# Finer groups in the state prefix, another load order, and FFN scaling two pieces ahead, in an attention + FFN layer on 8 cores

## The chip, the cores and the metric

One Trainium2 chip, all 8 of its cores. Each core runs the same program on its own part of the data and exchanges nothing with the others. A core has five engines that run at once and wait for each other by semaphores: TensorE (PE), VectorE (DVE), ScalarE (ACT), GpSimd (POOL), and SyncE (SP), which only issues DMAs here. The metric is the device time in microseconds (us) of the slowest core.

## The reference

One layer in float32 on x of 2 x 2048 x 512, in two residual halves:

```python
x = x + attn(layernorm(x), wq, wk, wv, wo)
x = x + ffn(layernorm(x), 4-bit up and down weights with scales, biases, two LoRA pairs)
# attn: 16 query heads in 4 groups, each group shares a key/value head of width 128; rotary embedding;
# linear attention with decay, head h has its own rate lam[h] = 2^(-(h+1)/2):
scores = (q_i . k_j) * exp(-lam * (i - j))          # i >= j, no softmax
kv     = exp(-lam * 64) * kv + (k * k_dec)^T v      # the state, carried over chunks of the sequence
# ffn: y = relu(x @ ((w_up_q - 7.5) * s_up) + b_up + x @ a @ b), then the same with the down weights
```

## The kernel before, in words

A core owns one quarter (512 tokens, 4 chunks of 128) of one batch's sequence. To have the state at the start of its quarter without asking another core, it recomputes keys, values and state of all tokens before it: a window of 16 chunks, where chunks 0 to 11 are the **prefix** (`PRE_CHUNKS` = 12) and 12 to 15 its own.

Every float32 product is made from three single-pass products. Each operand is split into a high part (a rounding cast, ACT) and a low part (full minus high, on DVE or POOL), and `split_product` (lines 191 to 196) does low x high, high x low, high x high. So each tensor that PE reads passes PE -> ACT (high) -> DVE or POOL (low) -> PE.

**One prefix chunk n**: tokens are normalised (statistics on DVE, lines 913 and 916; scale and shift in `norm_scale`, on DVE or, for the pairs named in `LN_ON_POOL`, on POOL, lines 1489 to 1495; applied by ACT, line 1250), transposed by PE (`transpose_x`, line 623) and split (line 1272 ACT, line 966 DVE). PE makes keys and values by 12 products each (`keys`, `values`). DVE rotates the keys (lines 990 to 992), POOL adds the rotated half (`add_keys`, line 1501), ACT and DVE split them (lines 1277 and 1000). ACT copies the values out (line 1287), POOL multiplies them by each head's decay (`decay_values`, line 1519), ACT and DVE split the result (lines 1294 and 1005), and PE adds key^T times decayed value to the state sums, which stay in PSUM (`state_sums`).

Heads with a fast decay contribute nothing from far back. Groups 2 and 3 (heads 8 to 15, the long memory) are alive in all chunks, group 1 partly, group 0 only near the end (`first_live`). The groups go in two `HALVES`, (2, 3) and (0, 1): one cast and one subtraction over up to 1024 columns each.

**Order.** The order on each engine is written out by hand: each engine is a queue that runs strictly in that order, and a wait holds all that stands behind it. The first three chunks are written one by one, then loops run over n. In PE's loop the order is keys(n), transposes of chunk n + 1, values(n), state_sums(n - 1). On POOL, `add_keys(n)` for 2 < n <= 12 waits until DVE has made the first half's low part of chunk n - 1. ACT's `normalize(4)` stands behind `high_keys(2)`.

**Loads** are issued by SP in one order: tokens of chunk 0, key weights, tokens of chunk 1, value weights 4 and 5, rotary tables of the first 4 chunks, value weights 6 and 7, tokens of chunks 2 and 3 in one load, decay tables, chunks 4 and 5, the other tables, late weights, chunks 6 and 7.

**FFN** (from 274 us). 32 steps of PE (`STEPS`), and 32 weight pieces, made 6 steps ahead (`FFN_AHEAD`): from piece 6 on, DVE multiplies the integers by the scales (`whole_weight`, line 1083), then adds the LoRA product that PE left in one of two banks (line 1087). PE's product for piece j (lines 769 and 772) waits until piece j - 2 has been added. The integers come into 4 staging buffers, which that multiplication frees.

## Time and profile before

| what | us |
|---|---|
| median of 3 runs | 366.99 (366.89 to 408.24) |
| the profiled execution, its own time | 367.93 |
| its span, slowest core (the cores: 364.5 to 366.1) | 366.1 |
| PE busy | 353.5 (97%) |
| POOL busy | 252.9 |
| DVE busy | 269.0 |
| ACT busy | 187.2 |

The span runs from the first to the last instruction; 1.8 us of the run's time lie around it. A matmul record holds its pipelined latency too, so records overlap, and PE counts as busy in gaps up to about 0.16 us longer than its work.

### The profile page before, as it was taken

How to read it: one execution, taken by the hardware profiler on the slowest of the kernel's cores; microseconds unless marked ns; L12 is line 12 of the kernel's file. 1: busy time of each engine (PE TensorE's matmuls, PEld its weight loads, DVE VectorE, ACT ScalarE, POOL GpSimd, SP SyncE). 2: the span in 40 equal slices, each digit the busy share in tenths (PEclk: the TensorE clock that was granted, in tenths of full speed). 3: DMA queues.
4: the chain of work that ended last, by engine and by line, in shares of the span. 5: the costliest groups of instructions: out<-in, count | busy, mean ns of one | idle time of the engine just before them, and what ended most of it. 6: DMA issues, size and time to landing. Idle time of an engine off the chain costs nothing.

```text
span 366.1 us, 5190 instructions; the slowest of 8 cores (364.5 to 366.1 us)
## 1 busy us (share of the span) xinstructions
PE 353.5 (97%) x1744; PEld 298.5 (82%) x1744; DVE 269.0 (73%) x450; ACT 187.2 (51%) x320; POOL 252.9 (69%) x206
## 2 busy tenths in 40 slices
PE   7898999999999999999999999999999999999995
PEld 5687888888778878888888888888898888888884
DVE  5888768877879993987566466536969997889812
ACT  4555646556567866867545564454655324231310
POOL 1456867788888874966643765564368999999950
PEclk9999999999999999989999999999999999999999
DMA  7994000001000440742053434499537899798503
GB/s 178 288 326 150 2 2 0 0 2 57 2 1 0 81 121 0 195 152 65 23 144 88 115 57 88 135 184 210 105 74 155 186 246 180 188 157 196 59 0 115
DMA packets 23641, 39.60 MB, mean 108 GB/s; under 512 B 3136, under 2 KB 5952, under 8 KB 23616
## 3 DMA queue, kind: packets, MB, share of 16 engines
q1 hardware_dynamic: 23616, 39.28, 45.2%
q8 instruction: 14, 0.23, 0.3%
q14 instruction: 11, 0.09, 0.1%
HBM read 38.22 MB, written 1.05 MB: 107 GB/s over the span
## 4 chain that ended last, share of the span: by engine, by line
PE 80%; DVE 7%; POOL 5%; issue 2%; DMA 2%; ACT 2%; SPq 1%; DVEq 0%; POOLq 0%
PE bank_st L194 13%; PE bank_st L196 13%; PE bank_st L195 13%; PE bank_tr L719 4%; PE bank_k L194 4%; PE bank_k L196 4%; PE bank_k L195 4%; PE bank_v L196 3%; PE bank_v L194 3%; PE bank_v L195 3%; PE bank_tr L194 3%; PE bank_tr L195 3%; PE bank_tr L196 3%; POOL arena L1519 2%; DMA arena<-in_x 2%
## 5 line engine op out<-in xcount | busy, mean ns | idle before, releaser
L1482 POOL TENSOR_TENSOR w_ring_r<-w_ring,w_ring_r 128x512 fp32r<-128x512 f32 (+1 forms) x67 | 91.1, 1373 | 39.4 <-ACT w_ring_r L1259 39.0
L1519 POOL TENSOR_TENSOR arena<-arena,k_decay 128x512 f32<-128x512 f32 (+3 forms) x52 | 54.4, 1072 | 11.3 <-PE bank_st L196 10.5
L1259 ACT CAST w_ring_r<-w_ring 128x512 fp32r<-128x512 f32 (+1 forms) x71 | 41.9, 607 | 39.1 <-DVE w_ring L1087 36.9
L1083 DVE SCALAR_TENSOR_TENSOR w_ring<-arena,w_ring 128x512 f32<-128x512 int32 x26 | 36.1, 1389 | 0.0
L1294 ACT CAST arena_r<-arena 128x1024 fp32r<-128x1024 f32 (+6 forms) x30 | 25.7, 869 | 17.8 <-POOL arena L1519 17.8
L194 PE MATMUL bank_st<-xt_own_r,w_ring_r 128*128 128x512 f32 (+1 forms) x96 | 34.5, 359 | 0.0
L195 PE MATMUL bank_st<-xt_own_r,w_ring_r 128*128 128x512 f32 (+1 forms) x96 | 34.2, 356 | 0.0
L196 PE MATMUL bank_st<-xt_own_r,w_ring_r 128*128 128x512 f32 (+1 forms) x96 | 34.1, 356 | 0.0
L1005 DVE TENSOR_TENSOR arena_r<-arena,arena_r 128x1024 fp32r<-128x1024 f32 (+6 forms) x30 | 32.8, 1118 | 0.8 <-ACT arena_r L1294 0.7
L1501 POOL TENSOR_TENSOR arena<-arena,rot 128x384 f32<-128x384 f32 (+1 forms) x16 | 22.6, 1415 | 13.2 <-DVE arena_r L1005 12.7
L1533 POOL TENSOR_TENSOR rot<-rot,arena 128x512 f32<-128x512 f32 x16 | 20.7, 1295 | 13.9 <-ACT rot L1311 13.9
L1552 POOL TENSOR_TENSOR kt_own_r<-kt_own,kt_own_r 128x512 fp32r<-128x512 f32 x16 | 25.1, 1572 | 3.7 <-DVE kt_own_r L1098 3.6
L1060 DVE TENSOR_TENSOR bank_tr<-bank_tr,arena 128x512 f32<-128x512 f32 x16 | 11.2, 697 | 22.3 <-PE bank_tr L196 22.3
L194 PE MATMUL bank_st<-w_ring_r,arena_r 128*128 128x512 f32 (+1 forms) x68 | 26.5, 389 | 0.0
L196 PE MATMUL bank_st<-w_ring_r,arena_r 128*128 128x512 f32 (+1 forms) x68 | 26.3, 386 | 0.0
L195 PE MATMUL bank_st<-w_ring_r,arena_r 128*128 128x512 f32 (+1 forms) x68 | 26.2, 386 | 0.0
L1539 POOL TENSOR_TENSOR states_r<-states,states_r 16x512 fp32r<-16x512 f32 x10 | 13.6, 1365 | 17.3 <-ACT states_r L1335 16.9
L194 PE MATMUL bank_st<-arena_r 128*128 128x512 f32 (+3 forms) x52 | 20.4, 392 | 3.4 <-DVE arena_r L1005 1.8
L1098 DVE CAST kt_own_r<-kt_own 128x512 fp32r<-128x512 f32 x16 | 13.2, 826 | 13.9 <-ACT kt_own L1361 13.9
L1000 DVE TENSOR_TENSOR arena_r<-arena,arena_r 128x384 fp32r<-128x384 f32 (+1 forms) x15 | 14.3, 951 | 10.4 <-ACT arena_r L1277 10.4
L194 PEld LDWEIGHTS bank_st<-xt_own_r,w_ring_r 128*128 128x128 f32 x96 | 18.2, 190 | 2.9 <-issue 0.3
L196 PEld LDWEIGHTS bank_st<-xt_own_r,w_ring_r 128*128 128x128 f32 x96 | 18.2, 190 | 2.5
(175 smaller groups left out, 1016.0 us busy)
## 6 DMA issues: line engine op xcount, KB each, us to landing
w_ring<-in_w_attn SPq DMA_DIRECT2D x32, 256.0 KB, 4.5
arena<-in_w_ffn SPq DMA_DIRECT2D x32, 256.0 KB, 5.5
w_ring<-in_w_scale SPq DMA_DIRECT2D x64, 128.0 KB, 5.5
arena<-in_x SPq DMA_DIRECT2D x5, 512.0 KB, 9.3
states<-in_lora SPq DMA_DIRECT2D x10, 256.0 KB, 4.5
w_ring<-in_w_attn SPq DMA_DIRECT2D x8, 192.0 KB, 6.4
x_own<-in_x SPq DMA_DIRECT2D x2, 512.0 KB, 10.0
arena<-in_c_q_decay SPq DMA_DIRECT2D x4, 256.0 KB, 5.1
```

Of the source, the lines that this page charges most:

```text
L194: pe.matmul(out, ll, rh, start=first, stop=False, **how)
L195: pe.matmul(out, lh, rl, start=False, stop=False, **how)
L196: return pe.matmul(out, lh, rh, start=False, stop=last, **how)
L1005: dve.tensor_tensor(lo, full, hi.bitcast(F32), ALU.subtract).then_inc(vd_lo_ready, 1)
L1083: dve.scalar_tensor_tensor(w_full(p), stage[u % STAGES].bitcast(I32), CENTER, w_full(p), ALU.subtract, ALU.mult)\
L1259: act.copy(w_hi(p)[:, cols], w_full(p)[:, cols]).then_inc(w_hi_ready, 1)
L1294: act.copy(hi, full).then_inc(vd_hi_ready, 1)
L1482: pool.tensor_tensor(lo, full, hi.bitcast(F32), ALU.subtract).then_inc(w_lo_pool, 1)
L1501: pool.tensor_tensor(k, k, rot_b(n)[:, c0:W], ALU.add).then_inc(k_added, 1)
L1519: ins = pool.tensor_tensor(dst[:, heads, :], v, dec, ALU.mult)
L1533: pool.tensor_tensor(rot_b(hh), rot_b(hh), sin, ALU.mult).then_inc(q_rotated, 1)
L1552: pool.tensor_tensor(lo, full, hi.bitcast(F32), ALU.subtract).then_inc(h_lo_ready, 1)
```

## The change

In the prefix, groups 2 and 3 are decayed, split and waited for one at a time (`PREFIX_UNITS`), three units a chunk in place of two; the counts of the semaphores follow. POOL no longer waits ahead of `add_keys`. Chunks 2 and 3 are loaded and normalised singly. The first rotary tables hold 2 chunks and are loaded behind all value weights. The orders of ACT, DVE and PE are rewritten around this. In the FFN, the scaling goes two pieces ahead of the addition.

```diff
-X_GROUPS = 1 + CHUNKS // 2
-LN_GROUPS = ((0,), (1,)) + tuple((n, n + 1) for n in range(2, CHUNKS, 2)) + ...
-LN_ON_POOL = (3, 4, 5)
+X_GROUPS = 2 + CHUNKS // 2
+LN_GROUPS = ((0,), (1,), (2,), (3,)) + tuple((n, n + 1) for n in range(4, CHUNKS, 2)) + ...
+LN_ON_POOL = (4, 5, 6)
+PREFIX_UNITS = ((2,), (3,), (0, 1))
+SCALE_AHEAD = 2
-    LOW_ON_DVE = (0, 1, 4, 5, 7)
+    LOW_ON_DVE = (0, 1, 3, 6, 7)
+    def units(n):
+        return PREFIX_UNITS if n < PRE_CHUNKS else HALVES
...
@@ SP: loads
         for p in range(KT, 2 * KT):
             load_piece(p)
-            if p == KT + 1:
-                load_tok_tables(0)
+        load_tok_tables(0)
         load_x(2)
...
         load_x(4)
+        load_x(5)
@@ PE
+        values(2)
         transpose_x(3)
-        values(2)
         state_sums(1)
@@ DVE, from the first tokens on
         low_of_transposed(("x", 0))
+        low_weight(3)
         statistics(1)
         norm_scale(1)
-        low_weight(4)
-        low_weight(5)
-        rotate_keys(0)
+        low_weight(6)
         low_weight(7)
         low_of_transposed(("x", 1))
+        rotate_keys(0)
         statistics(2)
         norm_scale(2)
         low_keys(0)
         low_decayed(0, 0)
+        low_decayed(0, 1)
         low_of_transposed(("x", 2))
+        low_decayed(0, 2)
+        statistics(3)
         rotate_keys(1)
-        low_decayed(0, 1)
-        statistics(3)
+        norm_scale(3)
+        low_decayed(1, 0)
+        low_decayed(1, 1)
+        low_keys(1)
         rotate_keys(2)
-        low_decayed(1, 0)
-        low_keys(1)
+        low_decayed(1, 2)
         low_of_transposed(("x", 3))
-        low_decayed(1, 1)
+        statistics(4)
         low_keys(2)
-        statistics(4)
+        statistics(5)
         for n in range(3, PRE_CHUNKS + 1):
+            low_decayed(n - 1, 0)
+            low_decayed(n - 1, 1)
             rotate_keys(n)
-            for u in range(2):
-                low_decayed(n - 1, u)
+            low_decayed(n - 1, 2)
             low_of_transposed(("x", n + 1))
...
-            low_keys(n)
...
+            low_keys(n)
@@ DVE, FFN
+        for i in range(POOL_TILES, FFN_AHEAD + SCALE_AHEAD):
+            scale_weight(i)
         for i, (side, m) in enumerate(STEPS):
             if side == "up":
                 high_hidden(m)
             if i + FFN_AHEAD < len(FFN_PIECES):
                 whole_weight(i + FFN_AHEAD)
+            if i + FFN_AHEAD + SCALE_AHEAD < len(FFN_PIECES):
+                scale_weight(i + FFN_AHEAD + SCALE_AHEAD)
@@ ACT
+        high_weight(4)
         root(1)
-        high_weight(4)
         high_weight(5)
+        high_weight(6)
         normalize(1)
-        high_weight(6)
...
         high_keys(2)
         normalize(4)
@@ POOL
-        pool.wait_ge(ln_ready, 2)
...
         add_keys(0)
-        for u in range(2):
-            decay_values(0, u)
+        for i in range(3):
+            decay_values(0, i)
         decay_values(1, 0)
+        decay_values(1, 1)
         add_keys(1)
-        decay_values(1, 1)
-        norm_scale(3)
+        decay_values(1, 2)
+        norm_scale(4)
         for n in range(2, CHUNKS):
-            if 2 < n <= PRE_CHUNKS:
-                pool.wait_ge(vd_lo_ready, 2 * (n - 1) + 1)
             add_keys(n)
```

## Rows read from the trace of the kernel before

**Rows 1.** The page, part 1: busy us, share of span, instructions.

```profile
PE 353.5 (97%) x1744; PEld 298.5 (82%) x1744; DVE 269.0 (73%) x450; ACT 187.2 (51%) x320; POOL 252.9 (69%) x206
```

**Rows 2.** What PE waited for: us in total, times, longest.

```profile
PE bank_st L194 <- DVE arena_r L1005: 1.8, 4, 0.9
...
PE bank_v L194 <- DVE w_ring_r L955: 1.5, 1, 1.5
PE bank_st L194 <- DVE arena_r L1000: 1.3, 1, 1.3
...
PE bank_v L769 <- DVE w_ring L1087: 0.8, 1, 0.8
...
PE bank_tr L632 <- POOL arena L1501: 0.3, 1, 0.3
```

**Rows 3.** Stretch view: us; busy (count) of PE, PEld, DVE, ACT, POOL; clock, DMA.

```profile
152.00:156.00 4.00, 4.00 (x17) 3.33 (x16) 3.56 (x7) 2.85 (x6) 3.21 (x4) 0.81 0.88 220
```

**Rows 4.** Timeline of PE: start, us, instruction, [idle before, releaser].

```profile
1.52 4.56 PE L831 MATMUL bank_st<-rot 128*128 128x256 f32 x12 [1.52 <-DVE ln_zero L1105]
...
7.36 1.89 PE L831 MATMUL bank_st<-rot 128*128 128x256 f32 x8
...
13.35 0.45 PE L194 MATMUL bank_v<-w_ring_r,arena_r 128*128 128x384 f32 x1 [1.48 <-DVE w_ring_r L955]
...
29.65 0.50 PE L194 MATMUL bank_st<-arena_r 128*128 128x512 f32 x1 [1.26 <-DVE arena_r L1000]
```

**Rows 5.** DMA issued at 4.0 us (to landing), and DVE's splits of weights 4, 5.

```profile
w_ring<-in_w_attn SPq DMA_DIRECT2D x1, 192.0 KB, 6.6
```

```profile
12.74 1.02 DVE L955 TENSOR_TENSOR w_ring_r<-w_ring,w_ring_r 128x384 fp32r<-128x384 f32 x2
```

**Rows 6.** Timelines of DVE, POOL, ACT and PE: the road of chunk 4's tokens.

```profile
24.69 1.27 DVE L913 BATCH_NORM_STATS2 ln_stats<-arena 128x6 f32<-128x512 f32 x2
26.00 0.25 DVE L916 BATCH_NORM_AGGREGATE ln_mv<-ln_stats 128x2 f32<-128x6 f32 x2
...
29.51 0.68 DVE L966 TENSOR_TENSOR arena_r<-bank_tr,arena_r 128x512 fp32r<-128x512 f32 x1
...
41.80 0.19 POOL L1489 TENSOR_TENSOR ln_ve<-ln_mv,ln_eps 128x2 f32<-128x2 f32 x1
...
43.84 1.02 POOL L1501 TENSOR_TENSOR arena<-arena,rot 128x384 f32<-128x384 f32 x1
...
30.66 0.51 ACT L1277 CAST arena_r<-arena 128x384 fp32r<-128x384 f32 x1 [1.75 <-POOL arena L1501]
31.08 0.81 ACT L1250 ACTIVATE arena<-arena,ln_nmr,ln_rstd 128x512 f32<-128x512 f32 x1
...
33.59 0.60 PE L623 MATMUL bank_tr<-ident,arena 128*128 128x128 f32 x4
```

**Rows 7.** SP's issue of the load of chunks 6, 7, and its landing.

```profile
12.11 3.79 SPq L538 DMA_DIRECT2D arena<-in_x  x1
```

```profile
arena<-in_x SPq DMA_DIRECT2D x1, 512.0 KB, 11.9
```

**Rows 8.** Timelines of DVE and POOL: splits of decayed values, an addition of keys.

```profile
27.90 1.23 DVE L1005 TENSOR_TENSOR arena_r<-arena,arena_r 128x1024 fp32r<-128x1024 f32 x1 [0.69 <-ACT arena_r L1294]
...
95.45 3.06 DVE L1005 TENSOR_TENSOR arena_r<-arena,arena_r 128x1024 fp32r<-128x1024 f32 x2
```

```profile
97.45 2.20 POOL L1501 TENSOR_TENSOR arena<-arena,rot 128x512 f32<-128x512 f32 x1 [1.16 <-DVE arena_r L1005]
```

**Rows 9.** Timeline of DVE at the start of the FFN.

```profile
275.04 0.43 DVE L1098 CAST kt_own_r<-kt_own 128x512 fp32r<-128x512 f32 x1 [1.97 <-ACT kt_own L1361]
...
277.44 1.77 DVE L1083 SCALAR_TENSOR_TENSOR w_ring<-arena,w_ring 128x512 f32<-128x512 int32 x1
279.24 0.69 DVE L1087 TENSOR_TENSOR w_ring<-bank_v,w_ring 128x512 f32<-128x512 f32 x1
```

More of the change, by code:

```diff
@@ L50 @@
 LN_CHUNKS = CHUNKS + OWN_CHUNKS
[L51 to L56 removed]
+X_GROUPS = 2 + CHUNKS // 2
+LN_GROUPS = ((0,), (1,), (2,), (3,)) + tuple((n, n + 1) for n in range(4, CHUNKS, 2)) + tuple((n,) for n in range(CHUNKS, LN_CHUNKS))
+LN_ON_POOL = (4, 5, 6)
 LN_STEPS = [(kind, i) for i in range(len(LN_GROUPS)) for kind in ("statistics", "scale")
@@ L568, in _ @@
         sp.dma_start(b_up, dram["b_up"]).then_inc(ffn_tables_loaded, 16)
-        for i in range(5, ln_group_of(PRE_CHUNKS)):
+        for i in range(6, ln_group_of(PRE_CHUNKS)):
             load_x(i)
```

109 lines of the change are left out of this document (63 added, 46 removed).

## The prediction, made before the changed kernel ran

> **What bounds the kernel now.** The page comes first: PE is busy 353.5 of 366.1 us [rows 1], so all that this change can win is time in which PE stands, since it takes no product away. The table of PE's waits says where it stands: 1.8 us in four waits for low parts of decayed values, 1.5 for a value weight, 1.3 for low keys, 0.3 for an added key of the own chunks, all ahead of 110 us, and 0.8 for a LoRA-added weight at the start of the FFN [rows 2]. That is 5.7 us. PE's records overlap (0.39 us of record at 0.23 us of pace), so each stand costs some 0.15 us more than its idle says: 9 stands, 1.3 us. **7 us is the ceiling**, 1.9% of the span. The clock is the other loss: over 152 to 156 us, and with small changes from 151 to 167, the granted clock is 0.81 of the higher level of 2.4 GHz, while PE had been busy without a gap [rows 3]. The change does not touch that stretch, and I leave it as it is.
>
> **The first chunks.** PE's value product at 13.35 stood 1.5 us for weight 4 [rows 4], because DVE splits it at 12.74 behind the statistics of chunk 1 [rows 5], though the weight lands at 4.0 + 6.6 = 10.6 [rows 5]. Now ACT casts it ahead of `root(1)` (0.5, the 384-column cast in rows 6), POOL splits it (1.0, as its 384-column addition in rows 6): ready at 12.1. PE starts 1.1 us earlier, waits 0.4 for weight 5, the next on POOL, and begins keys(1) about 0.85 earlier. The tables now land behind weights 6 and 7: those come some 0.8 us earlier for 256 KB less ahead of them, the tables as much later, near 13; they are first needed by `rotate_keys(0)`, now moved behind the transposed split of chunk 1, at 15.6. That move costs the gain again: POOL's addition of keys 0 ends at 17.5 and only then come the decays of chunk 0, at the same time as before. So the first sums begin at 21.6, before at 21.8.
>
> **The single groups.** From here the split units pay. After the first sums POOL decays group 2 while PE still sums group 3. Low keys 1 are ready at 27.95 (behind two 512-column subtractions, by half of 1.23 each [rows 8]), PE passes its 1.3 us stand [rows 2, 4] and starts the sums of chunk 1 at 28.15, before 29.65, and keys(3) at 29.9. **At this point the kernel is 1.5 us ahead.** The price of a split cast or subtraction is one more start-up, under 0.2 us, 12 times on ACT and on DVE; it lies beside PE, ACT is busy half of the time and DVE three quarters [rows 1]. Uncovered it would be at most 12 x 0.2 on each.
>
> **The order gap at chunk 4.** Here something is late next. The statistics of chunks 4 and 5 stood on DVE at 24.69, well ahead of the split of chunk 3's transposed tokens at 29.51 [rows 6]. In the new order they stand behind that split. What waits for them is long: POOL's `norm_scale(4)`, with `add_keys(2)` and the decays of chunk 2 queued behind it on POOL; ACT's `high_keys(2)` waits for that addition, and `normalize(4)` stands behind it on ACT; and PE's transposes of chunk 4 stand behind keys(3). By the rows: the split ends at 29.8; statistics and aggregates 1.5 (24.69 to 26.2) give 31.35; POOL's four small operations 2.1 (41.80 to 43.84) give 33.5; the addition 1.0 gives 34.5; ACT's cast 0.5 and the normalisation 0.8 give 35.8 [rows 6]. PE has begun keys(3) at 29.9 and is through at 32.0. It stands 3.9 us and transposes at 35.9, before at 33.59: **2.3 us behind**, the whole lead spent and more. The tokens of these chunks move back in the load order, behind 1.28 MB of tables and late weights. Their place is the one that chunks 6 and 7 had, with 512 KB less ahead of them: those landed at 12.1 + 11.9 = 24.0 [rows 7], ahead of the need at 29.8, so the load adds nothing. DVE stands too, in front of low keys 2, until 35, and then owes the statistics of chunks 6, 7: it gives the low decayed values of chunk 2 at 38.1, PE wants them at 38.4.
>
> **The loop over n.** From chunk 3 on the new DVE order takes the low decayed values of groups 2 and 3 ahead of the rotation, and the low keys behind the statistics. Counted from the start of keys(n): POOL decays group 2 from 1 us before it, DVE has both low parts at about 2.7, rotation to 3.7, group 1 to 4.0; PE asks for the sums at 4.5 to 6.3. So the waits for low decayed values (1.8) and for the added key (0.3) should go [rows 2], with 0.15 for each of the five: **2.9 us back**. After the prefix the kernel is 2.3 - 2.9 = 0.6 us ahead.
>
> A rule is to be weighed here. DVE's subtraction of 1024 columns took 1.23 alone, but two took 3.06 where POOL worked beside them; POOL's addition took 2.20 at 97.45 against 1.02 elsewhere (with 384 columns) [rows 6, 8]. POOL's dropped wait kept just these apart. Freed, `add_keys` lies beside the group 1 part and the transposed split: I take 0.6 us more for each on DVE, 9 times, not on PE's path while the 3 us of slack above hold. The Trainium skill, in "SBUF — State Buffer", "Who interferes with whom", calls the port pair of the two engines an exclusive lock, so one side stands for the other's whole instruction. By it DVE would lose a whole addition, 9 times, and the slack would still cover it; the trace agrees (3.06 is about the two subtractions and POOL's work of 1 us).
>
> **The FFN.** PE's stand of 0.8 at 280.07 waits for the addition of piece 7, at 279.24, which stood behind its own scaling of 1.77 [rows 2, 9]. DVE idles 1.97 us ahead of 275.04 [rows 9]; pieces 6 and 7 are now scaled there, so piece 7 is added at about 278.5 to 279.1, in time: 0.8 + 0.15, **1.0 us**. The bounds are 0 (another scaling of 1.77, of piece 8, now stands ahead) and 1.0. In the steady part PE does not wait in the trace, so nothing is to be won. A piece is now scaled two steps (6 us) and some 2 us of DVE's work after its slot is freed; its load takes 5.5 and the issue 1. That fits by about 1.5 us and costs nothing; if it misses, DVE stands, and four steps of ready weights cover it.
>
> **The sum**: 0.6 + 1.0 = 1.6 us faster than the profiled execution: 366.1 - 1.6 = 364.5 of span. Its own time is 367.93, but the median of the runs shown is 366.99; taken off the median it is **365.4**.
>
> **The rivals.**
> *A, no order gap* (0.17). If POOL and ACT pass chunk 4 in time, the lead of 1.5 stays and the later waits go too: 1.5 + 2.9 + 1.0 = 5.4, which gives 361.6. For it: the waits of rows 2 are all addressed. Against: three queues hang on statistics that stand behind a split which PE also waits for, so the gap doesn't depend on when the stage begins.
> *B, the waits come back* (0.2). The collisions on the shared port and DVE's lateness after chunk 4 keep half of the loop's waits: 1.5 less, about 366.9, no change. For it: 1.77, 2.20 and 3.06 [rows 8, 9]. Against: DVE's quarter of idle time.
> *C, slower, by the clock* (0.15). PE's stand of 3.9 us at 32 us is longer than any behind the first product in the trace (1.5), and the chip may grant PE the lower level of 1.2 GHz for what follows. The kernel's own start has the price: 12 warm-up records took 4.56 us, later 8 took 1.89 [rows 4], 0.38 against 0.24, so 1.7 us lost; and if values(3) and the sums of chunk 2, 3.9 us of PE, ran at half speed, 3.9. It decides once the stand is long enough to lower the clock; with it the time is 365.4 + 1.7 to 3.9 = 367.1 to 369.3, that is 0.1 to 2.3 slower than the median. The Trainium skill, in "TensorE: Matmul & The Clock Gate", "HAM oscillation — how this bites in real kernels", says that waits between bursts of matmuls throttle the clock again; no row here shows a fall after a stand.
> *D, the fall at 151 us moves or lengthens*, 16 us at 0.81 being 3 us (0.05).
>
> **How the numbers follow.** The forecast has 0.43. Its own range is 364.4 to 366.4 (the FFN's bounds and 1 us on the gap). The range takes in B and C up to its price at the middle and half of A's way: 362.5 to 368.2. 2% of the median, about what can be told from no change, is 7.3 us. A gain of that size is above the ceiling of 7 us, and a loss needs C and D together: faster 0.03, within 0.94, slower 0.03.
>
> **What will show it.** PE's waits: the one for weight 4 gone or under 0.5; a single stand of 3 to 5 us ahead of the transposes near 32 to 36, released by ACT's normalisation, and POOL idle ahead of its small operations until DVE's aggregates; no waits for low decayed values after 45 us; no wait at the ninth LoRA product; a granted clock of 1.00 from 32 to 50 us (C: near 0.5). I am wrong if the transposes of chunk 4 run before 34 us, if the waits for low decayed values are there after chunk 5, or if FFN steps wait for loads.

## The result, and the profile after

The changed kernel takes **371.12 us** (median of 4 runs, 370.51 to 371.93), the kernel before 366.89 beside it: ratio 1.0117, interval [1.0089, 1.0145]. It is 4.2 us slower, where 1.6 faster was forecast, and above the range. Ratios leave out the executions in which one die ran slower as a whole; where a median below would hold such runs, the one without them is given.

What TensorE (PE) waited for in the changed kernel, on the slowest core, 7: us in total, times, longest.

```profile
PE bank_tr L639 <- ACT arena L1280: 4.1, 3, 2.9
...
PE bank_st L197 <- issue: 1.2, 2, 0.9
PE bank_tr L648 <- POOL arena L1538: 1.2, 1, 1.2
...
PE bank_st L197 <- DVE arena_r L1024: 0.3, 1, 0.3
```

Every wait that the change aims at is gone or small: the one for weight 4 (1.5 before), the low keys (1.3) and the low decayed values (1.8 in 4) [rows 2]. In their place stand 2.9 us ahead of the transposes of chunk 4, 1.0 ahead of those of chunk 2, and 1.2 where the own chunks' keys are transposed (0.3 before). On cores 0, 2 and 3 the wait for weight 4 is only traded: there PE waits 0.9 to 1.1 us at its longest for value weights that POOL splits. The `issue` wait of 0.9 is core 7's alone.

The timelines of PE, VectorE (DVE), POOL and ScalarE (ACT) on core 7 show the road to the largest stand.

```profile
27.65 0.66 PE L639 MATMUL bank_tr<-ident,arena 128*128 128x128 f32 x4 [0.20 <-ACT arena L1280]
35.32 1.12 PE L639 MATMUL bank_tr<-ident,arena 128*128 128x128 f32 x4 [2.90 <-ACT arena L1280]
...
26.09 0.21 DVE L961 TENSOR_SCALAR ln_nmr<-ln_mv,ln_rstd 128x1 f32<-128x1 f32 x1
...
29.30 0.68 DVE L984 TENSOR_TENSOR arena_r<-bank_tr,arena_r 128x512 fp32r<-128x512 f32 x1
29.90 1.27 DVE L931 BATCH_NORM_STATS2 ln_stats<-arena 128x6 f32<-128x512 f32 x2
...
34.58 0.83 DVE L1018 TENSOR_TENSOR arena_r<-arena,arena_r 128x384 fp32r<-128x384 f32 x1 [3.12 <-ACT arena_r L1307]
...
31.53 0.19 POOL L1526 TENSOR_TENSOR ln_ve<-ln_mv,ln_eps 128x2 f32<-128x2 f32 x1 [4.37 <-DVE ln_mv L934]
...
33.01 0.99 POOL L1538 TENSOR_TENSOR arena<-arena,rot 128x384 f32<-128x384 f32 x1
...
34.03 0.51 ACT L1307 CAST arena_r<-arena 128x384 fp32r<-128x384 f32 x1 [5.10 <-POOL arena L1538]
34.45 0.81 ACT L1280 ACTIVATE arena<-arena,ln_nmr,ln_rstd 128x512 f32<-128x512 f32 x1
```

The statistics of chunks 4 and 5 run at 29.90, before at 24.69 [rows 6]. POOL idles 4.37 us for them, ACT 5.10 for the keys that stand behind them on POOL, and PE gets its tokens last. The scale chain of chunk 3 alone ends only at 26.09; this row matters later.

The stretch view of cores 7 and 4 (columns as in [rows 3]; the number after POOL's is the granted clock, 1.00 being the higher level, 2.4 GHz):

```profile
30.00:40.00 10.00, 7.10 (x30) 6.78 (x30) 6.81 (x17) 4.15 (x7) 5.97 (x9) 0.72 0.16 57
40.00:50.00 10.00, 10.00 (x55) 9.34 (x55) 7.96 (x15) 5.98 (x11) 8.36 (x11) 0.94 0.01 2
```

```profile
30.00:40.00 10.00, 7.09 (x40) 6.17 (x38) 6.81 (x18) 4.53 (x8) 5.32 (x9) 1.00 0.22 78
40.00:50.00 10.00, 9.82 (x54) 8.69 (x54) 9.37 (x16) 5.31 (x10) 9.77 (x11) 1.00 0.01 2
```

Both cores stand 2.9 us. On core 7 and six others the granted clock then falls (0.72 to 0.89 over 30 to 40 us), on core 4 it stays. The comparison of core 4 with the profiled core of before so holds no change of clock but one: before's own fall at 151 to 167 us [rows 3], which no core of the changed kernel shows.

| PE starts | before | changed, core 4 | difference |
|---|---|---|---|
| transposes of chunk 2 | 21.14 | 21.19 | +0.05 |
| transposes of chunk 4 | 33.59 | 35.96 | +2.37 |
| transposes of chunk 5 | 40.05 | 42.91 | +2.86 |
| transposes of chunk 12 | 93.98 | 95.54 | +1.56 |
| transposes of chunk 13 | 103.08 | 104.90 | +1.82 |
| transposes of keys 12 | 108.10 | 110.79 | +2.69 |
| last own-chunk transposes | 135.23 | 137.93 | +2.70 |
| attention, after the fall in before | 172.82 | 174.34 | +1.52 |
| last product | 361.99 | 364.28 | +2.29 |

The step from one row to the next is the same on all cores where the clock is (from chunk 2 to chunk 4 12.43 to 12.47 us before, 14.75 to 14.79 changed). The first row is not: the cores of one execution reach chunk 2 at 19.79 to 21.14 us before and at 20.55 to 21.86 changed, and the core of before in this table is the latest of its eight. The medians of the eight cores are 20.89 and 21.37. In the traces of the runs below they are 20.5 to 21.2 with the old start (b2, f1, h2, h3, h4, i4) and 21.2 to 21.8 with the new one (e1 to e3, g1 to g3, h1). **So the start loses 0.5 us, which the table's +0.05 hides**, and for the typical core all rows below it are too small by 0.4. The earliest and the latest core, before and then changed:

```profile
19.79 0.66 PE L623 MATMUL bank_tr<-ident,arena 128*128 128x128 f32 x4 [0.16 <-ACT arena L1250]
21.14 0.66 PE L623 MATMUL bank_tr<-ident,arena 128*128 128x128 f32 x4 [0.19 <-ACT arena L1250]
```

```profile
20.55 0.66 PE L639 MATMUL bank_tr<-ident,arena 128*128 128x128 f32 x4 [1.02 <-ACT arena L1280]
21.86 0.66 PE L639 MATMUL bank_tr<-ident,arena 128*128 128x128 f32 x4 [0.99 <-ACT arena L1280]
```

The fall cost before's profiled execution 2.70 - 1.52 = 1.2 us; its other executions mostly lack it (typical core 364.3 us of span at clock 1.00; the profiled core of [rows 3] 366.1). So 2.3 + 1.2 + 0.4 = 3.9 us of the 4.2, which is also the distance of the typical cores (364.3 and 368.5 us of span).

At chunk 12 the rows of core 7 (DVE, POOL, PE) are:

```profile
104.18 2.97 DVE L1024 TENSOR_TENSOR arena_r<-arena,arena_r 128x512 fp32r<-128x512 f32 x2
107.07 0.68 DVE L1008 TENSOR_TENSOR arena<-bank_k,arena 128x512 f32<-128x512 f32 x1
...
101.67 4.93 POOL L1557 TENSOR_TENSOR arena<-arena,k_decay 128x512 f32<-128x512 f32 x4
108.49 2.17 POOL L1538 TENSOR_TENSOR arena<-arena,rot 128x512 f32<-128x512 f32 x1 [1.89 <-DVE rot L1010]
...
110.72 0.66 PE L648 MATMUL bank_tr<-ident,arena 128*128 128x128 f32 x4 [1.16 <-POOL arena L1538]
```

Keys 12 are rotated at 107.07, behind two low parts that take 2.97 us beside POOL's 4.93. In the FFN (core 7, DVE) the scaling of pieces 6 and 7 begins at 274.75, not in the idle time that I had counted on, and two scalings wait for their scales:

```profile
274.75 1.80 DVE L1100 SCALAR_TENSOR_TENSOR w_ring<-arena,w_ring 128x512 f32<-128x512 int32 x2
...
L1100 DVE SCALAR_TENSOR_TENSOR w_ring<-arena,w_ring 128x512 f32<-128x512 int32 x26 | 31.1, 1200 | 1.5 <-DMA w_ring<-in_w_scale 1.5
L1119 DVE CAST kt_own_r<-kt_own 128x512 fp32r<-128x512 f32 x16 | 17.2, 1072 | 16.9 <-ACT kt_own L1393 16.9
```

### The profile page after: what moved, and what is told of

It reads as the page before. It is cut to its first block, busy times and chain, and to the rows that moved or that the text cites. A ratio compares the mean times of both kernels' runs of the same rounds, so it can differ in the third digit from the quotient of the medians.

```text
span 369.0 us, 5221 instructions; the slowest of 8 cores (367.8 to 369.0 us)
## 1 busy us (share of the span) xinstructions
PE 355.0 (96%) x1744; PEld 300.0 (81%) x1744; DVE 275.0 (75%) x465; ACT 189.2 (51%) x333; POOL 255.7 (69%) x206
## 4 chain that ended last, share of the span: by engine, by line
PE 66%; DVE 17%; issue 5%; POOL 3%; DMA 3%; ACT 3%; SPq 2%; DVEq 0%; POOLq 0%
PE bank_st L197 11%; PE bank_st L198 11%; PE bank_st L199 11%; DVE arena_r L1024 4%; PE bank_tr L737 4%; PE bank_v L199 3%; PE bank_v L197 3%; PE bank_v L198 3%; PE bank_tr L197 3%; PE bank_tr L198 3%; PE bank_tr L199 3%; PE bank_k L199 3%; PE bank_k L197 3%; PE bank_k L198 3%; DMA w_ring<-in_w_attn 2%
## 5 line engine op out<-in xcount | busy, mean ns | idle before, releaser
L1519 POOL TENSOR_TENSOR w_ring_r<-w_ring,w_ring_r 128x512 fp32r<-128x512 f32 (+1 forms) x67 | 93.8, 1414 | 37.0 <-ACT w_ring_r L1289 36.6
L1557 POOL TENSOR_TENSOR arena<-arena,k_decay 128x512 f32<-128x512 f32 (+3 forms) x52 | 57.9, 1139 | 6.4 <-PE bank_st L199 6.3
L1024 DVE TENSOR_TENSOR arena_r<-arena,arena_r 128x512 fp32r<-128x512 f32 (+6 forms) x42 | 44.1, 1065 | 3.1 <-ACT arena_r L1325 2.5
L1325 ACT CAST arena_r<-arena 128x512 fp32r<-128x512 f32 (+6 forms) x42 | 27.9, 675 | 16.4 <-POOL arena L1557 16.2
L1100 DVE SCALAR_TENSOR_TENSOR w_ring<-arena,w_ring 128x512 f32<-128x512 int32 x26 | 31.1, 1200 | 1.5 <-DMA w_ring<-in_w_scale 1.5
L1119 DVE CAST kt_own_r<-kt_own 128x512 fp32r<-128x512 f32 x16 | 17.2, 1072 | 16.9 <-ACT kt_own L1393 16.9
L1590 POOL TENSOR_TENSOR kt_own_r<-kt_own,kt_own_r 128x512 fp32r<-128x512 f32 x16 | 24.0, 1498 | 5.9 <-DVE kt_own_r L1119 5.8
L1393 ACT ACTIVATE kt_own<-bank_st,b_up 128x512 f32<-128x512 f32 x16 | 11.0, 690 | 30.5 <-PE bank_st L199 28.5
## 6 DMA issues: line engine op xcount, KB each, us to landing
x_own<-in_x SPq DMA_DIRECT2D x2, 512.0 KB, 10.3
```

Of the source, the lines that this page charges most:

```text
L1024: dve.tensor_tensor(lo, full, hi.bitcast(F32), ALU.subtract).then_inc(vd_lo_ready, 1)
L1100: dve.scalar_tensor_tensor(w_full(p), stage[u % STAGES].bitcast(I32), CENTER, w_full(p), ALU.subtract, ALU.mult)\
L1325: act.copy(hi, full).then_inc(vd_hi_ready, 1)
L1519: pool.tensor_tensor(lo, full, hi.bitcast(F32), ALU.subtract).then_inc(w_lo_pool, 1)
L1557: ins = pool.tensor_tensor(dst[:, heads, :], v, dec, ALU.mult)
L1590: pool.tensor_tensor(lo, full, hi.bitcast(F32), ALU.subtract).then_inc(h_lo_ready, 1)
```

## The experiments

Seventeen runs, in five batches. The kernel before ran beside each: 366.95, 366.82, 366.87, 366.67 and 367.01 us.

### Batch 1: the gap, the clock, the FFN

**e1_stats4_early**
```
 (DVE)  low_keys(1)
+       statistics(4)
        rotate_keys(2)
        low_decayed(1, 2)
        low_of_transposed(("x", 3))
-       statistics(4)
```


> The changed kernel with the statistics of chunks 4 and 5 on DVE moved ahead of the rotation of chunk 2 (they stood behind the transposed split of chunk 3). Theory 1 (the order gap and the clock): PE's stand of 2.9 us ahead of the transposes of chunk 4 goes to under 0.5; DVE's 1.5 us of statistics now lie ahead of that split, so keys(3) starts about 1.3 later; the transposes run at about 33.6 (35.3 in the changed kernel), no core shows a granted clock under 0.95 from 32 to 50 us, the transposes of chunk 5 come at about 40.2 instead of 44.4, and of those 4.2 us at least 3.5 reach the end: 367.0 to 367.8. Rival 2 (the lead is lost elsewhere, the loop takes any gain back): the later chunks wait again and the time stays within 1 us of 371.1. Rival 3 (the clock falls for another reason, for instance the load of the DMAs): the stand goes but the clock still falls by 35 us, 369.0 to 369.8.

369.72 us, ratio 1.0074 [1.0050, 1.0099]. The stand of 2.9 us is gone and the clock is 1.00 from 30 to 50 us on every core. But the statistics now hold up the low parts of chunk 1 (core 3, PE):

```profile
32.11 0.33 PE L197 MATMUL bank_st<-arena_r 128*128 128x128 f32 x1 [1.02 <-DVE arena_r L1024]
```

The transposes of chunk 4 start 13.1 us after those of chunk 2 instead of 14.8. A third of the loss is mended (1.4 us; 1.8 on the typical core), less than the 3.5 expected. So the gap is real, but it isn't all, and the move I blamed isn't all of the gap.

**e2_busy_stand**
```
 (PE)   keys(n)
+       if n == 3: 24 x matmul(bank_st[0][:, 0:P], ident, ident)   # results unused
        transpose_x(n + 1)
```


> The changed kernel, with 24 matmuls of 128x128 on the unit matrix (about 2.6 us, into a bank that nobody reads there) between keys(3) and the transposes of chunk 4, which fill PE's stand. They add work that no output uses. Theory 1: the stand of the transposes stays where it is (they still run at about 35.3 to 35.6), but PE is busy through it and the granted clock stays at 1.00 on all cores; the values of chunk 3 run at a pace of 0.17 us a product instead of 0.32, and the time falls by the clock's share alone, 2.3 to 2.6 us, if the loop behind does not take it back: 368.5 to 369.2. Rival 2 (the loop takes it back: in the changed kernel core 4 had no clock fall and ended no earlier than its neighbours): 370.5 to 371.5. Rival 3 (clock falls for another reason): clock still under 0.9 from 35 to 42 us, 371 to 372.

371.85 us, 1.0130 [1.0089, 1.0171]. The filler was too long, 0.23 us each (core 0):

```profile
33.55 5.52 PE L872 MATMUL bank_st<-ident 128*128 128x128 f32 x48
```

With it the clock is 1.00 on all cores from 30 to 50 us: the fall comes from the stand. What it costs stays open here, as the filler ran over the stand: the transposes of chunk 4 come 2.3 us later than in the changed kernel, counted from those of chunk 2 (17.0 against 14.8). Yet from chunk 2 to the last own-chunk transposes both kernels take 116.8 us, so behind chunk 4 the loop gives back time that only PE had lost. g3 below repeats the run with a fitting length.

**e3_no_scale_ahead** (the scaling put back ahead of its own piece's addition)
```
 (DVE)  -for i in range(POOL_TILES, FFN_AHEAD + SCALE_AHEAD): scale_weight(i)
        +scale_weight(i + FFN_AHEAD)
         whole_weight(i + FFN_AHEAD)
        -scale_weight(i + FFN_AHEAD + SCALE_AHEAD)
```


> The changed kernel with the FFN's scaling put back right ahead of its addition, in the same step; the prefix is that of the changed kernel. Between the last transposes of the FFN's input and the end the changed kernel took 93.6 us on its slowest core and the kernel before 92.1. Theory 1 (the scaling ahead costs, by loads that DVE has to wait for and by POOL's contention): that stretch is back at 92.1 to 92.4, the time falls by 0.8 to 1.5 us, to 369.6 to 370.4, and DVE's waits for the scales' loads (1.5 us) are gone. Rival 2 (the scaling ahead is neutral or a gain, the 1.5 us come from the state in which the FFN is entered): the stand ahead of the LoRA product at 280 us is 0.8 again and the time is 371.1 to 372.

370.39 us, 1.0093 [1.0065, 1.0121]. The stand of 0.8 us at the ninth LoRA product is back, and yet the kernel is 0.7 faster: the FFN is 0.33 us longer than before's, against 0.76 with the scaling ahead (both on cores at clock 1.00).

**b2_gap_in_before** (the kernel before, with `statistics(3)`, which there is the pair 4, 5, moved behind chunk 3's transposed split)
```
 (DVE)  low_decayed(0, 1)
-       statistics(3)
        rotate_keys(2)
        low_decayed(1, 0)
        low_keys(1)
        low_of_transposed(("x", 3))
+       statistics(3)
```


> The kernel before with one move: the statistics of chunks 4 and 5 on DVE go behind the transposed split of chunk 3, as in the changed kernel; all the rest is the kernel before. Theory 1: the order gap appears here too. The split ends at about 28.7, PE stands 2.5 to 3.5 us ahead of the transposes of chunk 4 (0 before) and runs them at 34.7 to 35.5 instead of 33.6; the granted clock falls on most cores after it and the transposes of chunk 5 come 3 to 5 us later than at 40.0. Some of it is covered by the waits of 1.8 us that the later chunks had anyway: the end is 2 to 4 us later, 369.0 to 371.0. Rival 2: without the new split units and load order the move costs only its own stand, no clock fall: 367.5 to 368.5. Rival 3: hidden, 366.9.

370.46 us, 1.0090 [1.0060, 1.0121]: 3.5 us for one moved operation. Counted from those of chunk 2, the transposes of chunk 5 come 3.2 us later (22.1 against 18.9), the old loop gives none of it back, and the clock stays at 1.00 on all cores; the longest single stand there is 1.3 us. **The order gap is confirmed as a cause, without any of the rest of the change.**

### Batch 2: chunk 12, the clock's price, the single groups alone

**g1_k12_between** (e1, and at chunk 12 one low part behind the rotation)
```
 (DVE)  low_decayed(n - 1, 0)
-       low_decayed(n - 1, 1)
+       if n < PRE_CHUNKS: low_decayed(n - 1, 1)
        rotate_keys(n)
+       if n == PRE_CHUNKS: low_decayed(n - 1, 1)
        low_decayed(n - 1, 2)
```


> The changed kernel with two moves of VectorE's order: the statistics of chunk 4 ahead of the rotation of keys(2) (as in the first experiment), and at chunk 12 alone the rotation of the keys between the two low parts of chunk 11's last single groups instead of behind both. My theory: the second part of the loss is TensorE's stand of 1.2 us at the transposes of keys(12) (110.72, released by POOL's product of the rotation), because two low parts of 2.97 us stand before the rotation; with one of them behind it the stand falls to 0.3 us or less and the median is 0.9 to 1.1 us below the first experiment's (about 368.6). Rival: POOL's own decay of chunk 11 (4.93 us in 4) holds the rotation's POOL half, then the stand stays at 1.2 and the time at 369.7. Second rival: the low part put behind is now late for the sums of chunk 11, a stand of about 1 us there and no change.

367.76 us, 1.0027 [1.0014, 1.0039], 2.0 below e1; the typical core 1.3. The stand at keys 12 is gone. Core 0, DVE, POOL, PE:

```profile
103.41 1.52 DVE L1024 TENSOR_TENSOR arena_r<-arena,arena_r 128x512 fp32r<-128x512 f32 x1
104.85 0.68 DVE L1008 TENSOR_TENSOR arena<-bank_k,arena 128x512 f32<-128x512 f32 x1
...
106.12 0.68 DVE L1024 TENSOR_TENSOR arena_r<-arena,arena_r 128x512 fp32r<-128x512 f32 x1
...
100.89 4.94 POOL L1560 TENSOR_TENSOR arena<-arena,k_decay 128x512 f32<-128x512 f32 x4
106.27 1.67 POOL L1541 TENSOR_TENSOR arena<-arena,rot 128x512 f32<-128x512 f32 x1 [0.44 <-DVE rot L1010]
...
108.67 0.60 PE L648 MATMUL bank_tr<-ident,arena 128*128 128x128 f32 x4
```

Of two equal low parts the one beside POOL's decays takes 1.52 us, the one behind them 0.68. The rotation reads the keys from PSUM and takes 0.68 beside POOL as well as alone. Reordered, the rotation fills the time in which a low part would only stand. The rule in the Trainium skill, "SBUF — State Buffer", "Who interferes with whom", that VectorE contends with POOL's reads when both its inputs are in SBUF, and not with one such input, fits both.

**g2_scale_back** (g1 with the scaling put back, as in e3)

> As the run before it, and the scaling of the FFN pieces put back to where it was (right ahead of the piece's cast). My theory: in the FFN the scaling two pieces ahead costs about 0.45 us (the third experiment against the changed kernel), so the time falls by another 0.4 to 0.5 us, to about 368.1. Rival: that difference was one of the chunks before; then it is equal to the run before within 0.2.

367.33 us, 1.0027 [1.0010, 1.0043]: 0.4 less, and 0.6 on the typical core. As expected; with e3 it puts the scaling ahead at 0.4 to 0.7 us of loss.

**g3_fitting_fill** (e2 with 12 matmuls in place of 24)

> The changed kernel, with 12 extra float32 matmuls of 128 columns (2.7 us by the 0.22 us each that the second experiment showed) in TensorE's stand of 2.9 us ahead of the transposes of chunk 4. They give no result that is used. The second experiment's 24 took 5.4 us and overran the stand; these fit it. If the stand's cost is the stand plus a lower clock behind it, the transposes of chunk 4 stay at 35.3 to 35.6, the granted clock is 1.00 on every core from 30 to 50 us, the transposes of chunk 5 start 1 to 2 us earlier than in the changed kernel, and the median falls by 0.5 to 1.5 us (369.6 to 370.6). If the clock costs nothing in the end, because the loop's waits on VectorE and POOL take it up, the clock is 1.00 and the time stays at 371.1 within 0.3.

370.93 us, 1.0119 [1.0103, 1.0136]: the same as the changed kernel. PE on core 4:

```profile
32.99 2.84 PE L872 MATMUL bank_st<-ident 128*128 128x128 f32 x24
36.10 0.66 PE L639 MATMUL bank_tr<-ident,arena 128*128 128x128 f32 x4 [0.27 <-ACT arena L1283]
```

The filler fits the stand, and the clock is 1.00 on all eight cores. From chunk 2 to the end this core stays 0.11 to 0.21 us behind the changed kernel's core 4, which had the idle stand and no fall; so the filler itself costs nothing. The changed kernel's core 7, with the fall, is 2.15 us further behind its core 4 at the transposes of chunk 5 than at those of chunk 4 (44.42 against 42.91, after 35.32 against 35.96), and level with it at chunk 10 (78.88 and 78.86). As it had been 0.64 ahead, 0.66 of the 2.15 is not given back there. The other cores with a fall show two groups. On cores 1 and 7 (clock 0.73 and 0.72 over 30 to 40 us) the fall cost 2.2 us up to chunk 5, and 0.6 is left at the last own-chunk transposes. On cores 0, 2, 3, 5 and 6 (0.83 to 0.89) it cost 0.8 to 1.0, and less than 0.1 is left. **So the clock's fall cost 0.8 to 2.2 us for a moment, and the loop gave nearly all of it back on five cores and three quarters on two.** That DVE and POOL pace these chunks, and not PE, fits this and e2. In the time of the kernel the fall is worth 0.2 us (371.12 against 370.93), inside the 0.3 of the theory that it costs nothing in the end.

**f1_single_groups_only** (before's loads, weight order, pairs of norms and FFN; from the change only `units`, the single groups on ACT, DVE, POOL and PE, and the loop's order; chunk 12 as in g1)
```
+PREFIX_UNITS = ((2,), (3,), (0, 1))
 (POOL) -pool.wait_ge(vd_lo_ready, 2 * (n - 1) + 1)
 (DVE)  +low_decayed(n - 1, 0); +low_decayed(n - 1, 1)
         rotate_keys(n)
        +low_decayed(n - 1, 2)
         ...
        +low_keys(n)        # last
```


> The kernel before in its loads, its order of weights, its grouping of the norms and its FFN, with only the single-group units of the first two halves' long-memory groups and the loop's new order (low parts ahead of the rotation, low part of the keys last, no wait of the low parts for POOL), and chunk 12's rotation between the two low parts. My theory: these are the parts that gave 2.8 us back in the loop of the changed kernel, and the stand at chunk 4 came from the moved statistics alone, which stay here where they were. So TensorE's stands on VectorE's low parts (8 stands, 3.3 us before) go, no stand of more than 1 us comes at chunk 4, and the time is 2 to 3 us below the kernel before: 364 to 365. Rival: the loop's gain can only be had when TensorE is already late (it is slack that is taken up); then it is within 0.5 us of the kernel before, 366.5 to 367.4.

**364.00 us, 0.9924 [0.9909, 0.9939]: 2.8 us faster than before**, and 7.1 faster than the changed kernel. PE's waits (core 2):

```profile
PE bank_v L197 <- DVE w_ring_r L973: 1.0, 1, 1.0
PE bank_v L787 <- DVE w_ring L1108: 0.8, 1, 0.8
PE bank_v L197 <- POOL w_ring_r L1516: 0.5, 1, 0.5
PE bank_st L197 <- DVE arena_r L1024: 0.4, 1, 0.4
...
PE bank_tr L639 <- ACT arena L1278: 0.3, 1, 0.3
```

No stand above 0.4 us is left between 20 us and the FFN. The transposes of chunk 4 start at 32.09, before at 33.59; counted from those of chunk 2 they are 1.35 us earlier (11.10 against 12.45), so nearly all of the lead of 1.5 us that I had worked out was there to be had.

### Batch 3: each remaining part, put into the kernel of 364.0 us

**h1_start_order** (f1 with the changed kernel's start)
```
-LOW_ON_DVE = (0, 1, 4, 5, 7)
+LOW_ON_DVE = (0, 1, 3, 6, 7)
 (SP)   -if p == KT + 1: load_tok_tables(0)      # amid the value weights
        +load_tok_tables(0)                      # two chunks', behind them
 (DVE)  low_of_transposed(("x", 1))
        +rotate_keys(0)                          # was ahead of weight 7
```


> The last run's kernel (only single groups and the loop's order, 364.0 us) and, put into it, the changed kernel's start: the tables of two chunks behind the value weights and the rest of them behind the third load of x, value weight 3, 6, 7 low on VectorE instead of 4, 5, 7, keys(0) rotated behind the transposed split of chunk 1. Norms stay in pairs. The changed kernel's derivative with both of its stands mended (367.3 us) is 3.3 us behind 364.0; its transposes of chunk 2 stand 1.3 us and those of chunk 4 3.3 us behind. My theory: the start's order costs 0.5 to 1.3 us of that (365 or so), and the separate norms the rest. Rival A: the start's order gains, since values(0) don't wait for weight 4 any more (about 363). Rival B: it costs all of it (367).

365.14 us, 0.9961 [0.9935, 0.9986], 1.1 behind f1. PE on core 0:

```profile
21.46 0.66 PE L638 MATMUL bank_tr<-ident,arena 128*128 128x128 f32 x4 [1.24 <-ACT arena L1277]
```

The value products no longer wait for DVE, but the rotation of keys 0, at 13.47 in f1, comes at 15.63, and chunk 2's statistics behind it at 16.63 instead of 16.16. On this pair of cores half a microsecond stays at every later landmark (0.40 to 0.53). The medians of the eight cores show the whole: the transposes of chunk 2 start at 21.73 against 20.55, and the last product 1.2 us later. From the transposes of chunk 1 to those of chunk 2 every core takes 7.7 us here, in f1 6.5 to 7.4.

**h2_single_norms** (f1 with chunks 2 and 3 normed singly, chunk 3 in the changed kernel's place; the statistics of chunks 4 and 5 stay early, so the gap at chunk 4 is not in this run)
```
+LN_GROUPS = ((0,), (1,), (2,), (3,)) + ...
 (DVE)  low_decayed(0, 2)
        statistics(3)
       +norm_scale(3)
       +statistics(4)
        low_decayed(1, 0)
```


> The kernel of 364.0 us and, put into it, the changed kernel's norms of chunks 2 and 3 one by one (two more root and scale steps, six loads of x ahead instead of five), with the statistics of chunks 4 and 5 where they are in the 364.0 kernel. The start's loads and weights stay. My theory: the added statistics, scale and root of chunk 3 (a scale chain of some 1 us on VectorE ahead of chunk 1's low parts) and the later load of x for chunks 4 and 5 cost 2 to 2.8 us (366 to 366.8), as the separate load of chunk 3 also lets the transposes of chunk 2 begin no earlier. Rival: they cost nothing that lasts (364.0 to 364.5), and all of the 3.3 us is the start's order.

367.64 us, 1.0014 [0.9997, 1.0031]: **3.6 us, more than all that the single groups gain.** ACT and PE on core 3, where f1's ACT row is below them:

```profile
27.32 0.81 ACT L1281 ACTIVATE arena<-arena,ln_nmr,ln_rstd 128x512 f32<-128x512 f32 x1 [1.56 <-DVE ln_nmr L962]
...
28.19 0.66 PE L640 MATMUL bank_tr<-ident,arena 128*128 128x128 f32 x4 [2.81 <-ACT arena L1281]
```

```profile
22.72 0.83 ACT L1278 ACTIVATE arena<-arena,ln_nmr,ln_rstd 128x512 f32<-128x512 f32 x1
```

As a pair, chunk 3 is normalised at 22.72. Normed singly, its statistics stand behind chunk 0's low parts, and it is normalised at 27.32. The clock falls on four of eight cores behind the stand of 2.8 us. Here are cores 3 and 7 over 30 to 40 us:

```profile
30.00:40.00 10.00, 10.00 (x59) 9.44 (x58) 9.09 (x20) 6.55 (x12) 7.15 (x9) 1.00 0.18 57
```

```profile
30.00:40.00 10.00, 10.00 (x47) 9.55 (x47) 7.84 (x19) 5.32 (x10) 5.77 (x8) 0.77 0.24 76
```

Core 7 reaches the transposes of chunk 4 3.1 us after core 3, and the last product 1.95 after it. Less the 0.3 us that it was behind at chunk 2 already, the fall cost 2.8 us and 1.6 stay, where 0.6 of 2.2 stayed in the changed kernel. In f1's order PE has hardly a pause in the loop that could take up a loss; that this is the reason is argued, not tested.

**h3_scale_ahead_on_f1** (f1 with the scaling two pieces ahead)

> The kernel of 364.0 us with the scaling of the FFN pieces two pieces ahead, as in the changed kernel. By the third experiment (changed kernel without it 0.6 faster) and the pair 367.87 / 367.33 it costs 0.5 us; so 364.5. Rival: the cost there was the granted clock or the moment at which the loads of the scales came, and here it gains the 0.5 us of the shorter stand ahead of lora piece 9: 363.5.

365.09 us, 0.9936 [0.9912, 0.9960]: 1.1 more than f1, but 0.4 on the typical core (362.1 and 361.7) and 0.4 in the trace from the last own-chunk transposes to the end. The other two pairs gave 0.7 and 0.4; the three agree on a loss of about half a microsecond. DVE waited 2.9 us for scales in this trace, none in f1's.

**h4_loop_order_in_halves** (the kernel before, in halves, with the loop's order alone)
```
 (POOL) -pool.wait_ge(vd_lo_ready, 2 * (n - 1) + 1)
 (DVE)  +low_decayed(n - 1, 0)
         rotate_keys(n)
        +low_decayed(n - 1, 1)
         ...
        +low_keys(n)        # last
```


> The kernel before, still in halves (two groups a unit), with only the loop's order changed: the low part of the first half ahead of the rotation of the keys, the second behind it, the low part of the keys last, no wait of POOL for the low part. If the gain of 2.9 us comes from the order and the wait, it is 364 to 365 as with single groups; if it comes from the shorter units (the first sums can start when one group is done), it stays at 366 to 367. My theory: half and half, 365.3, with TensorE's stands on the low parts (3.3 us in 8 before) down to 1 to 2 us.

365.99 us, 0.9971 [0.9949, 0.9993]: 0.9 of f1's 2.8. PE's waits (core 1):

```profile
PE bank_tr L623 <- ACT arena L1250: 1.5, 2, 1.1
PE bank_st L194 <- DVE arena_r L1000: 1.3, 1, 1.3
PE bank_st L194 <- DVE arena_r L1005: 1.1, 1, 1.1
```

Low decayed values fell from 1.8 us in 4 waits to 1.1 in one; the low keys' 1.3 stay. Up to chunk 4 nothing is won (12.44 us from chunk 2, before 12.45), where f1 wins 1.35. The loop's order gives less than I thought. The other two thirds came with the shorter units and the order of the first three chunks that goes with them; these two were not taken apart.

### Batches 4 and 5: are separate norms dear, or their place?

**i1_norm3_early** (h2 with chunk 3's chain right behind chunk 2's)
```
 (DVE)  norm_scale(2)
       +statistics(3)
       +norm_scale(3)
        low_keys(0)
```


> The kernel of the tenth experiment (single groups, norms of chunks 2 and 3 one by one, 367.6 us) with the statistics and the scale of chunk 3 right behind those of chunk 2, ahead of chunk 0's low parts, and its root on ScalarE one step behind chunk 2's. Theory of place: the stand of 2.8 us ahead of chunk 3's transposes goes, but VectorE's chain for two separate norms is 5.4 us where the pair took 3.8, so chunk 0's low parts and sums are 1 to 1.6 us later; the time is 364.5 to 365.8. Theory of the chain itself: the cost of 3.6 us stays within 1 us (366.6 or more).

364.69 us, 0.9939 [0.9924, 0.9954]. 3.0 of the 3.6 us are gone: **it was the place.** 0.4 to 0.7 is left. In the traces 0.2 of it lies between chunks 2 and 4, where the longer chain is, and 0.3 behind the own chunks: PE stands 0.3 us at the transposes of the FFN's input in each run whose chunks 2 and 3 are normed singly (the changed kernel, e3, g2, h2, i1, i3), and in none with the pair (before, b2, h4, f1, h1).

**i2_norm3_early_in_after** (the changed kernel with that move, chunk 4's statistics where chunk 3's were, and ACT's and PE's order of chunk 3 as in f1)

> The changed kernel with that one move: statistics and scale of chunk 3 right behind chunk 2's, the statistics of chunks 4 and 5 where chunk 3's were, and with them the orders that hang on it (transposes of chunk 3 ahead of the values of chunk 2, the casts of ScalarE as in the 364.0 kernel). Chunk 12's rotation and the FFN's scaling stay as changed. Theory of place: 371.1 less 2.9 (stand at chunk 4) less 1.5 to 2 (transposes of chunk 3), with the loop's recovery that is then not needed: 366.5 to 368. If the start's new weight order or the separate chains hold it up, it stays at 369 to 370 as the first experiment did.

368.45 us, 1.0053 [1.0032, 1.0073]: 2.7 less than the changed kernel, a little above the 366.5 to 368 that I expected. The stand ahead of chunk 4 is gone, one of 1.9 us stands ahead of chunk 2's transposes.

**i3_after_mended** (i2 with chunk 12 as in g1 and the scaling put back)

> As the run before it, with chunk 12's rotation between the low parts and the FFN's scaling put back. These gave 1.8 and 0.5 us in the changed kernel's earlier derivatives: 364.5 to 366, 1.5 to 2.3 under the run before. If it is 364.0 or less, the separate norms and the new start cost nothing and all of the loss is order on VectorE.

367.13 us, 1.0018 [1.0002, 1.0034], not the 364.5 to 366 expected. On core 0, ACT and PE:

```profile
21.02 0.29 ACT L1269 ACTIVATE ln_std<-ln_mv,ln_eps 128x1 f32<-128x1 f32 x1 [1.13 <-DVE ln_mv L934]
...
22.59 0.66 PE L639 MATMUL bank_tr<-ident,arena 128*128 128x128 f32 x4 [1.95 <-ACT arena L1280]
```

**i4_f1_again** (f1 in five rounds)

> The kernel of 364.0 us once more, in more rounds beside its relatives: 363.8 to 364.3, ratio to before 0.991 to 0.993.

364.31 us, 0.9931 [0.9918, 0.9943]: the gain over before is confirmed, at 2.4 to 2.8 us.

**j1_root3_behind** (i3 with chunk 2's normalisation on ACT ahead of chunk 3's root)

> The changed kernel mended at chunk 3's norm, at chunk 12 and in the FFN (367.1 us), with one more move on ScalarE: chunk 2's normalisation ahead of chunk 3's root and the cast of chunk 0's second single group. If the stand of 1.9 us ahead of chunk 2's transposes is all that is left, it falls to about 0.5 and the time is 365.4 to 366.0. If the new start and the separate norms cost more together than apart for another reason, it stays above 366.5.

367.52 us, 1.0019 [0.9993, 1.0044]: no gain, a miss. The stand at the transposes fell to 0.4 us and came back one step on, ahead of chunk 0's sums. PE on core 2:

```profile
23.90 0.47 PE L197 MATMUL bank_st<-arena_r 128*128 128x512 f32 x1 [1.99 <-DVE arena_r L1024]
```

On five of the eight cores, not this one, the clock over 20 to 30 us was 0.83. The new start puts the rotation of keys 0 ahead of the two chains; they then fill DVE from 17 to 22.5 us in i3's trace, and chunk 0's low parts are late. **The new start and the separate norms cost more together (about 3) than apart (1.1 and 0.5).** How a start that keeps both would have to be ordered wasn't found.

## Why the prediction was wrong

**The parts, priced by the runs.** From the changed kernel down to f1 each rung was run: the gap at chunk 4 and chunk 3's late norm mended together -2.7 (i2), chunk 12's order and the scaling -1.3 (i3), the new start and the single norms -3.1 (f1): 371.1 to 364.0. Priced one by one the parts are +1.1 for the new start, +3.6 for chunks 2 and 3 normed singly at the changed kernel's place, +0.5 for the scaling ahead, +1.3 for chunk 12's order (typical core, e1 to g1). They come to 370.5, but this sum has no term for the gap at chunk 4 (1.4 in e1, 3.5 in b2), so that it lands near 371.1 is luck: the parts don't simply add. The forecast had the single groups as the gain, and they are; it missed in what the rest takes away.

**Start: wrong, 0.2 ahead forecast and 0.5 behind measured.** Weight 4's wait went, but the 0.85 forecast for keys 1 didn't come: the transposes of chunk 1 start at 14.13 before and 13.92 changed by the medians of eight cores, and those of chunk 2 at 20.89 and 21.37. Nor does it come in h1, which has the start at 1.1 us. The step left out chunk 2's statistics, queued behind the moved rotation: from the transposes of chunk 1 to those of chunk 2 all eight cores take 7.45 us, before 6.6 to 7.3.

**Lead of 1.5 us: nearly right in f1** (1.35, counted from chunk 2). In the changed kernel it is 0.8 at the start of keys 3, counted in the same way (9.5 us against 10.3). Core 7 does begin chunk 1's sums at 28.23 (28.15 forecast), but it is the earliest core, and the row of before is of the latest.

**Order gap: right in place and mechanism; its size up to chunk 4 by luck** (2.3 behind forecast, +2.32 measured from chunk 2). The lead ahead of it was 0.8 and not 1.5, and the stand 2.9 us and not 3.9; the two misses nearly cancel. Two things were missing. Up to chunk 5 another 0.5 is lost. And the root lies one step earlier: chunk 3's own chain stands behind chunk 0's low parts. The diff moves chunk 3's transposes behind the values of chunk 2, and the prediction never asks why they have to move. h2 and i1 show the price of that chain's place: 3.0 us. e1, which mends only the step that I named, wins 1.4 us; i2, which mends both, 2.7.

**The loop's 2.9 us back: the largest miss of the prefix, it measured 1.3** (+2.86 at chunk 5 to +1.56 at chunk 12; f1 gives 1.3 over the same stretch). The loss in the old loop was sized well: from 40 to 94 us PE's pauses beyond its pace ahead of sums of 512 columns come to 2.87 us. They went. What the sum lacked is that the new order has pauses of its own, 0.1 to 0.3 each, ahead of the last unit's sums and of the product behind them (0.34 the longest): 1.5 us over these chunks in f1 and in the changed kernel alike. The timeline of core 4 has one:

```profile
47.16 0.39 PE L197 MATMUL bank_st<-arena_r 128*128 128x256 f32 x1 [0.17 <-DVE arena_r L1024]
```

The unit of groups 0 and 1 is now the last on DVE, behind the rotation; I had its time at 4.0 us against a need at 4.5 and took this for cover.

**Added key of chunk 12: wrong in sign.** I let its 0.3 go; it became 1.2, and keys 12 are another 0.9 us later. I had the rows for it, 3.06 us for two subtractions beside POOL [rows 8], and set 0.6 us per chunk against a slack of 3 us that I had worked out for the chunks of the prefix. At chunk 12 two full low parts stand ahead of the rotation beside POOL's four decays, and the slack is gone. The sentence that the trace agrees with a lock for a whole instruction doesn't hold either: two subtractions of 1.23 and POOL's work of 1.0 are 3.5 us, not 3.06; in g1 the low part beside the decays of 1.2 us each took 0.8 more.

**FFN: 1.0 us gain forecast, 0.76 loss measured, the largest miss of all,** on a core at clock 1.00; some 0.45 of it is the scaling. The stand at the ninth product went from 0.8 to 0.3 as forecast. But the idle time ahead of 275.04 [rows 9] was not used: the scalings are written behind the last splits of that stage and started at 274.75. The load that I gave 1.5 us of room missed: DVE waited 1.5 us for scales, and the cast of the hidden values ahead of the products went from 826 to 1072 ns. Which of these makes the half microsecond wasn't taken apart. 0.3 us of the loss is a stand at the transposes of the FFN's input that has nothing to do with the scaling, since e3 has it too. It comes with the single norms of chunks 2 and 3, far ahead of it: every trace with them has it, none with the pair (i1 above). By which way it comes is open.

**The sum again.** Forecast up to the own chunks' end: 0.6 ahead; measured 2.7 behind. The difference of 3.3 is 0.6 (gap, up to chunk 5), 1.6 (loop) and 1.1 (chunks 12 and 13). The FFN adds 1.8, and the start 0.5 that this pair of cores hides: 5.6 us of the 5.7 between 365.4 and 371.1. The ceiling of the prediction has a slip too, eight stands in [rows 2] and not nine; it changes nothing.

**Rivals.** A was out, as the gap came; f1 shows what the lead and the loop are worth without the gap, 2.4 to 2.8 us, and not the 4.4 that A has for them. B (half of the waits come back) was too small for what happened, and it happened besides the gap, in smaller pauses than its 1.77 to 3.06. C named what the clock does: the fall came at its place, on seven of eight cores, with 2.2 us on two of them, inside 1.7 to 3.9, and 0.8 to 1.0 on five. Its price in the end was 0.2, by g3. That the median lay above C's 369.3 comes from the terms above. D: before's fall at 151 us is in no core of the profiled execution after.

## What to carry to other kernels

Price a change to the order of several engines by its parts in the fastest version that they allow: here one good part (2.4 to 2.8 us) was bundled with three that each cost something, and only f1 shows it. When an operation is split in two or a pair in singles, follow the second half's own chain to the first engine that needs it, since its place in a strict order cost 3.0 us and its work only 0.4 to 0.7. Compare the cores of two executions by their medians, or by the time between two landmarks of one core: the best pair of cores here hid half a microsecond. And don't book a removed wait as its full gain: here half of it returned as pauses too short to be seen in the table of waits, which only the start times against the engine's pace show.

## What the runs showed of the hardware

- A stand of 2.9 us was followed by a lower granted clock on seven of eight cores of one execution, and not on the eighth. One of 2.8 us did it on four of eight (h2), stands of 1.9 to 2.0 us on three (i2), seven (i3) and five (j1) of eight; stands of 1.0 to 1.3 us (e1, b2) on none, and with PE kept busy through the stand (e2, g3) on none. "TensorE: Matmul & The Clock Gate", "HAM oscillation — how this bites in real kernels", of the Trainium skill says that waits between bursts of products throttle the clock; the traces agree on seven of eight cores, and not on the eighth with the same stand.
- What such a fall costs in the end differs: 0.8 to 2.2 us for a moment in the changed kernel, of which under 0.1 to 0.6 stayed at the end of the own chunks; 2.8 in h2, of which 1.6 stayed at the end.
- POOL's addition of keys took 2.17 us with VectorE's low parts and splits beside it, 1.67 in g1, 0.99 with 384 columns and VectorE waiting; a 512-column low part 1.52 beside POOL's decays and 0.68 behind them; a rotation that reads PSUM 0.68 in both.
- A float32 product of 128 by 128 by 128 columns took 0.23 us here (5.52 us for 24).
